# Ordering loop in batches of eight columns, records scattered in three parts, and a mish of three ScalarE passes

**Trace summary.** The page is one execution under the profiler, slowest core; times in us unless marked ns, Lnnn a source line. Parts: engine busy times, 40 slices in busy tenths (PEclk is TensorE's granted clock), DMA queues, the critical chain, the costliest instruction groups (busy, mean ns, idle before and its releaser), DMA issues. The chain is left out here.

```text
span 2320.2 us, 36936 instructions
## 1 busy us (share of the span) xinstructions
PE 2040.2 (88%) x11455; PEld 1110.0 (48%) x11455; DVE 1774.4 (76%) x3095; ACT 1455.3 (63%) x2429; POOL 1291.1 (56%) x1065
## 2 busy tenths in 40 slices
PE   0787688789988949999999987999999999999965
PEld 0433677546655624444444453455555554555422
DVE  8999899853333358888888853999999999999723
ACT  1999777521112225555555533999999999999822
POOL 0576677518720035444444204788888888888530
PEclk9999899889989979999999999999999999999988
DMA  2410100102143335433333304232222222222000
GB/s 115 165 28 14 55 0 0 59 31 78 41 117 95 90 92 158 131 100 101 93 93 96 71 15 135 87 92 77 77 72 77 77 72 77 77 68 81 10 0 22
DMA packets 81562, 170.33 MB, mean 73 GB/s; under 512 B 17378, under 2 KB 43221, under 8 KB 80449
## 3 DMA queue, kind: packets, MB, share of 16 engines
q0 software_dynamic: 35840, 98.88, 15.6%
q1 hardware_dynamic: 45624, 70.25, 9.0%
HBM read 144.93 MB, written 23.98 MB: 73 GB/s over the span
## 5 line engine op out<-in xcount | busy, mean ns | idle before, releaser
L884 PE MATMUL e_two_ps<-w,e_first 128*128 128x512 bf16 x1408 | 419.9, 380 | 0.1
L1631 ACT ACTIVATE u_msg<-u_t,slot_record 128x128 f32<-128x128 f32 x704 | 223.3, 390 | 93.3 <-DVE u_t L1687 93.3
L643 POOL DMA_INDIRECT sorted_records<-edge_record,slot_row x160 | 210.2, 1314 | 126.9 <-issue 57.7
L884 PE MATMUL e_two_ps<-w,e_first_low 128*128 128x512 bf16 x704 | 267.3, 380 | 0.0
L1816 POOL TENSOR_TENSOR e_first_low<-e_first 128x1024 bf16<-128x1024 f32 x88 | 250.1, 2842 | 21.9 <-DVE e_first L2007 21.9
L1821 POOL TENSOR_TENSOR e_msg_low<-e_act 128x1024 bf16<-128x1024 f32 x88 | 225.5, 2562 | 56.2 <-DVE e_act L2019 55.3
L1549 POOL DMA_INDIRECT u_got<-up_table,u_idx x176 | 186.0, 1057 | 76.8 <-issue 42.9
L2312 POOL DMA_INDIRECT e_got<-src_table,e_idx x176 | 186.7, 1061 | 70.5 <-issue 35.4
L884 PEld LDWEIGHTS e_two_ps<-w,e_first 128*128 128x128 bf16 x1408 | 134.5, 98 | 148.6 <-issue 2.2
L685 PE MATMUL pairs_ps<-cell_high,src_hot 128*128 128x144 bf16 x1180 | 153.8, 227 | 44.3 <-POOL cell_rest L709 22.3
L1595 PE MATMUL u_sum_ps<-u_msg,u_hot 128*125 128x512 f32 x352 | 185.2, 608 | 3.4 <-ACT u_msg L1631 3.4
(11 more groups left out here) (366 smaller groups left out, 5144.4 us busy)
## 6 DMA issues: line engine op xcount, KB each, us to landing
conv_w<-in_L_gnn_basis_dram SPq DMA_DIRECT2D x8, 1024.0 KB, 5.5
sorted_records<-pairs SPq DMA_DIRECT2D x5, 1408.0 KB, 10.9
edge_record<-in_edge_floats_dram SPq DMA_DIRECT2D x2, 3125.0 KB
later_w<-in_L_gnn_W_dram SPq DMA_DIRECT2D x6, 1024.0 KB
attr_parts<-h SPq DMA_DIRECT2D x22, 256.0 KB, 2.1
e_attrT<-attr_parts SPq DMA_DIRECT2D x44, 128.0 KB
e_dst_all<-dst_row SPq DMA_DIRECT2D x44, 125.0 KB
pairs<-in_edge_floats_dram SPq DMA_DIRECT2D x1, 3125.0 KB
```

The source lines that it names most:

```text
L643: pg.nc.gpsimd.indirect_dma_start(out=pg.sorted, out_offset=bass.IndirectOffsetOnAxis(ap=pg.slot_row[:, j:j + 1], axis=0), in_=pg.edge_rec ...
L884: last = nc.tensor.matmul(out, lhsT, rhs, start=(n == 0), stop=(n == len(pairs) - 1))
L1631: last = nc.scalar.activation(msg[:, k, at * MUL:(at + 1) * MUL], t12[:, k % 2, of], ACT.Copy, scale=pg.record[:, bass.ds(t, 1), Y + m])
```

**Starting point.**

| what | value |
|---|---|
| time, median of 3 runs (lowest to highest) | 2321.59 us (2320.09 to 2327.09) |
| profiled execution: time / span | 2321.93 us / 2320.2 us |
| mean granted TensorE clock | 0.965 of full speed |
| busy share of the span | PE 88%, VectorE 76%, ScalarE 63%, GpSimd 56% |

**Task.**

```python
h = relu(layernorm(x)); x = x + concat([h, segment_mean(h[src], dst)]) @ W.T + b          # layer 0
h = relu(layernorm(x)); x = x + two relational convolutions over (src, dst, type, weight) # layer 1
h = relu(layernorm(x)); x = x + equivariant message pass over (edge_attr_4, edge_attr_8)  # layer 2
h = relu(layernorm(x)); x = x + edge MLP                                                  # layer 3

# layer 1, twice:  agg[dst] += weight * sum_b comp[type, b] * (h @ basis_b)[src];  out = agg + bias + h @ loop
# layer 3:
mish = lambda x: x * tanh(softplus(x))
m = mish(mish(concat([h[src], h[dst], edge_attr_64]) @ W1 + b1) @ W2 + b2)
u = mish(concat([h, segment_sum(m, dst)]) @ W3 + b3) @ W4 + b4
out = layernorm(h + u) * gamma + beta
```

**Modification.**

- Ordering: 20 batches of eight columns with two buffers replace 160 columns with four. The lane, both key and the first two weight one-hots of a batch are each one VectorE operation of 1024 elements per partition, laid out so that two columns alternate in the innermost dimension; the eight tile one-hots stay single operations. ScalarE makes only the third weight one-hot, eight operations per batch, and clears a part of `pairs` after each batch from the fifth on; GpSimd clears the rest.
- Scatter: 64 columns of records in the ordering stage, 16 in layer 0, 80 (64 and 16) in the first convolution.
- Mish in the edge loop of layer 3: VectorE forms e(e+2) where it clamped e before, and ScalarE takes Exp, Ln and Exp; Square is gone.
- Layer 3 operands: TensorE reads `by_dst` directly at an address from a register, which it loads once per unit; VectorE no longer copies those rows. The one-hots of the edges are one VectorE operation per group and kind.

```diff
 EARLY = EC // 2
 LANDED = EC // 2
+FIRST = 64
+BATCH = 8
 PW = NB * P
 COEFS = 2 * BASES
 NAMED = 0x3F80
-STRIDE = 4
 SILU_2MOM = 1.679177
 EPS = 1e-5
 LIMIT = 20.0
-GROWN = float(np.exp(LIMIT))
+LOG_SCALE = 0.75 * 2.0 ** -64
+LOG_BIAS = 2.0 * LOG_SCALE
+SHARE_BIAS = float(np.log(2.0) + np.log(LOG_SCALE))
 
...
-        lane_hot = pg.sb("pair_lane_hot", [EP, 4, P], BF16, ctx)
-        tile_hot = pg.sb("pair_tile_hot", [EP, 4, PT], BF16, ctx)
-        key_hot = pg.sb("pair_key_hot", [EP, 4, 2, P], FP16, ctx)
-        weight_hot = pg.sb("pair_weight_hot", [EP, 4, 3, P], BF16, ctx)
+        TWOS = BATCH // 2
+        lane_hot = pg.sb("pair_lane_hot", [EP, 2, TWOS, P, 2], BF16, ctx)
...
+        HOTS = pairs.shape[1] - (3 * P + PT) * BATCH
+        weight_hot = pairs[0:EP, HOTS:HOTS + 2 * P * BATCH].bitcast(BF16)\
+            .rearrange("p (s c q l j) -> p s c q l j", s=2, c=2, q=TWOS, l=P)
+        rest_hot = pairs[0:EP, HOTS + 2 * P * BATCH:HOTS + 3 * P * BATCH].bitcast(BF16)\
+            .rearrange("p (s j l) -> p s j l", s=2, j=BATCH)
+        tile_hot = pairs[0:EP, HOTS + 3 * P * BATCH:].bitcast(BF16)\
+            .rearrange("p (s j t) -> p s j t", s=2, j=BATCH)
         comp = pg.sb("pair_comp", [P, 2, RELS * BASES], ctx=ctx)
         room = pg.h_room[:, :, :].rearrange("p b d -> p (b d)")
+        key_hot = room[0:EP, 0:2 * P * BATCH].bitcast(FP16)\
+            .rearrange("p (s c q l j) -> p s c q l j", s=2, c=2, q=TWOS, l=P)
         masks = room[:, 0:RELS * PT].rearrange("p (r t) -> p r t", t=PT)
...
         @block.gpsimd
         def _(pool):
             nc.gpsimd.memset(zero[:, :], 0.0).then_inc(zeroed, 1)
+            nc.gpsimd.memset(pairs[:, 0:CLEARED], 0.0)
             pool.wait_ge(pg.emptied, 16 * 5)
-            scatter_records(pg, range(0, EARLY))
-            pool.wait_ge(decoded, 1)
-            pairs = pg.pairs[:, :, :, :].rearrange("p s n d -> p (s n d)")
-            size = pairs.shape[1] // 4
-            for n in range(1, 4):
-                nc.gpsimd.memset(pairs[:, n * size:(n + 1) * size], 0.0)
+            scatter_records(pg, range(0, FIRST))
+            pool.wait_ge(placed, 1)
+            nc.gpsimd.memset(pairs[:, HOTS:], 0.0)
 
...
-            for i in range(EC // STRIDE):
-                for n in range(STRIDE):
-                    s = n % 4
-                    pe.wait_ge(keys_hot, STRIDE * i + n + 1)
+            for i in range(BATCHES):
+                s = i % 2
+                pe.wait_ge(keys_hot, i + 1)
+                for j in range(BATCH):
                     for c in range(2):
-                        nc.tensor.matmul(column(c), key_hot[:, s, c, :], tile_hot[:, s, :], start=False, stop=False)
-                    pe.wait_ge(weights_hot, STRIDE * i + n + 1)
-                    for c in range(3):
-                        last = nc.tensor.matmul(column(2 + c), weight_hot[:, s, c, :], tile_hot[:, s, :],
-                                                start=False, stop=False)
-                    last.then_inc(free, 1)
+                        nc.tensor.matmul(column(c), key_hot[:, s, c, j // 2, :, j % 2],
+                                         tile_hot[:, s, j, :], start=False, stop=False)
+                pe.wait_ge(weights_hot, i + 1)
+                for j in range(BATCH):
+                    for c in range(2):
+                        nc.tensor.matmul(column(2 + c), weight_hot[:, s, c, j // 2, :, j % 2],
+                                         tile_hot[:, s, j, :], start=False, stop=False)
+                pe.wait_ge(rests_hot, i + 1)
+                for j in range(BATCH):
+                    last = nc.tensor.matmul(column(4), rest_hot[:, s, j, :], tile_hot[:, s, j, :],
+                                            start=False, stop=False)
+                last.then_inc(free, 1)
             for n in range(3):
                 last = nc.tensor.matmul(slots_ps[:, n, 0:2 * PT], pg.ident16[:, :], zero[:, :], start=False, stop=True)
             last.then_inc(placed, 1)
...
         def _(act):
-            for i in range(EC // STRIDE):
-                for n in range(STRIDE):
-                    s = n % 4
-                    j = STRIDE * i + n
-                    act.wait_ge(lanes_hot, j + 1)
-                    act.wait_ge(free, j + 1)
-                    for c in range(3):
-                        last = nc.scalar.activation(weight_hot[:, s, c, :], lane_hot[:, s, :], ACT.Copy,
-                                                    scale=pg.weight_part[:, c, bass.ds(j, 1)])
-                    last.then_inc(weights_hot, 1)
-            act.wait_ge(pg.emptied, 16 * 5)
-            pairs = pg.pairs[:, :, :, :].rearrange("p s n d -> p (s n d)")
-            size = pairs.shape[1] // 4
-            nc.scalar.activation(pairs[:, 0:size], pg.ones[:, 0:1].broadcast_to([P, size]), ACT.Copy, scale=0.0)
+            size = (HOTS - CLEARED) // (BATCHES - WAITED)
+            for i in range(BATCHES):
+                act.wait_ge(lanes_hot, i + 1)
+                act.wait_ge(free, i + 1)
+                for j in range(BATCH):
+                    last = nc.scalar.activation(rest_hot[:, i % 2, j, :], lane_hot[:, i % 2, j // 2, :, j % 2], ACT.Copy,
+                                                scale=pg.weight_part[:, 2, bass.ds(BATCH * i + j, 1)])
+                last.then_inc(rests_hot, 1)
+                if i >= WAITED:
+                    act.wait_ge(pg.emptied, 16 * 5)
+                    at = CLEARED + (i - WAITED) * size
+                    to = pairs[:, at:at + size]
+                    nc.scalar.activation(to, pg.ones[:, 0:1].broadcast_to(list(to.shape)), ACT.Copy, scale=0.0)
             act.wait_ge(comp_in, 32)
             for k, r in enumerate(RELS_IN_ORDER):
                 act.wait_ge(masks_made, k + 1)
...
-            for i in range(EC // STRIDE):
-                for n in range(STRIDE):
-                    s = n % 4
-                    j = STRIDE * i + n
-                    dve.wait_ge(free, j + 1)
-                    nc.vector.tensor_scalar(lane_hot[:, s, :], pg.iota_lane[0:EP, 0:P],
-                                            pg.pair_lane[:, bass.ds(j, 1)], None, ALU.is_equal).then_inc(lanes_hot, 1)
-                    nc.vector.tensor_scalar(tile_hot[:, s, :], pg.iota_lane[0:EP, :],
-                                            pg.pair_tile[:, bass.ds(j, 1)], None, ALU.is_equal)
-                    for c in range(2):
-                        last = nc.vector.tensor_scalar(key_hot[:, s, c, :], pg.iota_lane[0:EP, 0:P],
-                                                       pg.pair_lane[:, bass.ds(j, 1)], pg.key_part[:, c, bass.ds(j, 1)],
-                                                       ALU.is_equal, ALU.mult)
-                    last.then_inc(keys_hot, 1)
+            def over(x, size):
+
+                return x.rearrange("p (q a j) -> p q a j", a=1, j=2).broadcast_to([EP, TWOS, size, 2])
+
+            def numbers(size):
+
+                return pg.iota_twice[0:EP, 0:size, :].rearrange("p (a l) j -> p a l j", a=1)\
+                    .broadcast_to([EP, TWOS, size, 2])
+
+            for i in range(BATCHES):
+                s = i % 2
+                at = slice(BATCH * i, BATCH * (i + 1))
+                dve.wait_ge(free, i + 1)
+                nc.vector.tensor_tensor(lane_hot[:, s, :, :, :], numbers(P), over(pg.pair_lane[:, at], P),
+                                        ALU.is_equal).then_inc(lanes_hot, 1)
+                for j in range(BATCH):
+                    nc.vector.tensor_scalar(tile_hot[:, s, j, :], pg.iota_lane[0:EP, :],
+                                            pg.pair_tile[:, bass.ds(BATCH * i + j, 1)], None, ALU.is_equal)
+                dve.wait_ge(lanes_hot, i + 1)
+                for c in range(2):
+                    last = nc.vector.tensor_tensor(key_hot[:, s, c, :, :, :], lane_hot[:, s, :, :, :],
+                                                   over(pg.key_part[:, c, at], P), ALU.mult)
+                last.then_inc(keys_hot, 1)
+                for c in range(2):
+                    last = nc.vector.tensor_tensor(weight_hot[:, s, c, :, :, :], lane_hot[:, s, :, :, :],
+                                                   over(pg.weight_16[:, c, at], P), ALU.mult)
+                last.then_inc(weights_hot, 1)
...
+            scatter_records(pg, range(FIRST, FIRST + 5))
             pool.wait_ge(bias_in, 16)
             for b in range(NB):
                 nc.gpsimd.tensor_tensor(pg.x[:, b, :], pg.x[:, b, :], bias[:, :], ALU.add).then_inc(biased, 1)
+            scatter_records(pg, range(FIRST + 5, EARLY))
...
+                sp.wait_ge(pg.scattered, 16 * EARLY)
+                late_records(pg, sp, FIRST, EARLY)
...
-                scatter_records(pg, range(EARLY, EC))
+                scatter_records(pg, range(EARLY, EARLY + FIRST))
+                pool.wait_ge(ends_named, 1)
+                scatter_records(pg, range(EARLY + FIRST, EC))
...
+                if c == 0 and n == NB:
```

(118 more changed lines are left out.)

80 lines of the change are left out of this document (38 added, 42 removed).

**After the run.** Change in run time: -0.87%.

The changed kernel takes 2303.91 us (median of 9 runs, 2289.20 to 2310.97); the kernel before took 2322.02 us beside it (9 runs). The ratio is 0.9913, with an interval of 0.9892 to 0.9934: 18 us faster, where 47 us were forecast. The profiled execution took 2300.14 us, with a span of 2298.4 us.

The account below looks back on a forecast made before the run. The prediction took ScalarE and VectorE to bind the ordering loop: 39 us less there, 3 from less clearing and 5 in layer 3 sum to 47 us, giving 2275 us, 8 times in 10 between 2250 and 2302 us.

Parts of the forecast that it names:

- The loop: Ordering loop: twenty batches of 5.0 to 5.3 us, plus filling and draining, take 105 us in place of 144, 39 less.
- less clearing: Decoding behind the ordering loop: less clearing there may give 3 us.
- The 64 scatters end within the loop and the decoding, so they do not give this back: Ordering stage: the 64 scatters that stay end within loop and decoding, so the loop's 39 us are kept.
- ScalarE and VectorE bind the loop: Ordering loop, 66 to 210 us: bound by ScalarE and VectorE, both busy for 143 of 144 us, TensorE for 121.
- Layer 3: Layer 3: Square, clamp and row copies lie off TensorE's path; 5 us gained, with what the pipeline's start gains.
- The 16 moved scatters run beside other work: Scatters moved out of the ordering stage: the 16 run beside other work.
- The strongest way to be slower: Ordering loop: pairs bring no second element per cycle; loop lasts 170 us, time about 2342 us; chance of slower 0.09.

**Why the prediction was too large.**

The direction was right and the size was not: 18 us were gained, 47 forecast. The time, 2303.91 us, lies 2 us above the forecast range.

- **The loop: right.** It was to take 105 us in place of 144. It took 108 us (65.5 us to the start of the decoding at 173.6), and VectorE's decoding behind it ended 37 us earlier (205.07 in place of 242.1). In a batch the five two-tensor operations start 0.60 us apart and take 3.0 us, as forecast; the eight tile one-hots take 1.7 us where 2.0 were forecast. The decoding itself took 31.5 us in place of 32.8: 1.3 us where less clearing was to give 3.
- **"The 64 scatters end within the loop and the decoding, so they do not give this back": wrong, and the main cause of the shortfall.** The sentence carried a price from the kernel before, 1.21 us and 0.3 us between two scatters (GpSimd's indirect DMAs of one column of records), into a loop of other VectorE operations. At that price the 64 would have ended near 175 us (an estimate: 78.0 us and 64 times 1.51 us). But in the new loop a scatter took 2.83 or 1.28 us in turn, two per batch of 4.72 us, so 2.36 us each with the gaps. The last one ended at 216.69 us, 12 us after VectorE, and with the last clearing and the barrier the pair stage began at 224.6 us, 19 us earlier than before, where VectorE alone would have allowed about 37. With 16 of the 64 scatters left out it began at 207.1 us and the kernel took 2289.79 us, 14 us less than the changed kernel.
- **What holds the scatters.** VectorE's two-tensor operations do. The queue of the record writes does not: a held scatter ends 1.04 to 1.06 us after a VectorE operation, in the changed kernel's loop (2.83 us), behind the 4.09 us of `pair_cell`, behind an f32 one of 7.85 us in layer 0 (3.33 us), and when the tile one-hots were interleaved with the two-tensor operations (58.13 us, released by the end of the loop). Nor does a busy VectorE as such: with 143.83 of 144 us of one-source operations the 80 scatters took 1.21 us on average. Why these operations do it is argued, not shown. The Trainium skill, page "SBUF — State Buffer", section "Who interferes with whom", says that a VectorE instruction with two SBUF inputs contends with a GpSimd instruction that reads SBUF. The traces agree that they collide: a scatter reads its rows' numbers in SBUF, and takes 2.83 us beside two-tensor operations and 1.21 without. On the length they say more: a scatter was held over several operations in a row, and yet for 0.2 us at most beside fourteen f32 operations of 0.44 us with two SBUF inputs, which wait for each other after every second one (the sums over relations in the decoding). The same section of the Trainium skill reports `tensor_tensor` as not stalling DMA and names `tensor_scalar` among the operations that can contend with GpSimd. In these traces `tensor_tensor` did stall the scatters, and beside `tensor_scalar` the scatters kept their 1.21 us and VectorE waited; the measurement decides.
- **A second collision, not foreseen.** GpSimd's new clearing of 10.76 us at the start held VectorE's first eight tile one-hots for 11.69 us. Without it the decoding came 10.2 us earlier, but the pair stage only 5.8 us, since the scatters then ended the stage; the kernel took 2298.48 us, 5.4 us less. That the loop took nearly the forecast 105 us is thus partly luck: batches of 4.72 us in place of 5.0 to 5.3 paid for it.
- **"ScalarE and VectorE bind the loop": holds as far as it was tested, but VectorE's time hid a wait.** With two of three ScalarE copies left out of the kernel before, its time was 2321.78 us, ratio 0.9996: relieving ScalarE alone gains nothing, since VectorE needs 0.89 us per column by itself. The three copies need as much, 3 times 0.295 us, and no run kept them beside the larger operations. And VectorE's 0.89 us were not all work: a column takes 0.80 us without scatters beside it and 0.91 with them. The larger operations bring it to 0.59 us, and they hold the scatters where the scatters had held VectorE.
- **Layer 3: right.** 5 us were forecast. With the edge loop of before put back the kernel took 2308.31 us, 4.4 us more, within the noise of the two medians; the profiles place a gain of about 6 us at the start of the loop. The loop runs at 8.69 us per unit either way; TensorE fills it.
- **"The 16 moved scatters run beside other work": too cheap.** In layer 0 GpSimd's additions to x now meet VectorE's split of the weights, which takes 7.85 us (3.13 before), and the lead over the kernel before falls from 19.8 to 16.3 us. In the first convolution it falls to 14.0: there ScalarE waits 13.8 us for loaded weights in place of 6.1, right behind the new load of the 16 columns' records; what slowed the load was not tested. By layer 2 the lead is 18.3 us again. The collision in layer 0:

```profile
434.75 6.23 POOL L1155 TENSOR_TENSOR x<-x,bias 125x512 f32<-125x512 f32 x5
...
435.61 7.85 DVE L1170 TENSOR_TENSOR w<-w 128x2048 bf16<-128x2048 f32 x1
441.17 3.33 POOL L681 DMA_INDIRECT sorted_records<-edge_record,slot_row  x1 [0.19 <-issue]
```

- **The strongest way to be slower** (no second element per cycle) did not happen: 0.67 ns per element.

Still open: which moments let a scatter through. In the changed kernel it is the stretch of eight one-source operations; with at most three of them in a row scatters passed until about 110 us and then none for 58 us, though the order of operations was the same in every batch. That execution was the longest of ten, so the usual hold may be shorter. The changed kernel's runs spread over 22 us (2289 to 2311), those of the interleaved one over 15 us, and those of the kernel before over 8 us; that the phase between GpSimd and VectorE differs from run to run would fit, but only one execution of each was profiled.

**What to carry to other kernels.**

When one engine's operations are exchanged for a faster kind, re-price what other engines do beside them, and ask which queue ends the stage then: a scatter of 1.21 us, 1.51 with its gap, cost 2.36 us beside two-tensor operations, and that took back 18 of 37 us. When two engines are both busy for 143 of 144 us, relieving one alone gains nothing, and busy time can hide waiting: compare an operation's time with a stretch in which the other engine rests. A long GpSimd operation put where VectorE starts its critical loop can cost its full length.

**What the runs showed of the hardware that was not expected.**

- One indirect scatter on GpSimd can be held for 58 us by a VectorE loop that mixes two-tensor and one-source operations without a pause, and it ends 1.06 us after the loop's last two-tensor operation.
- Eighty scatters beside one-source 16-bit VectorE operations, back to back, took 1.18 to 1.37 us each. There VectorE paid: its four operations of a column took 0.80 us without scatters and 0.91 us on average beside them.
- A GpSimd clearing of 10.76 us, which only writes, held one-source VectorE operations to its end (11.69 us for eight that take 1.62 without it).
